# A Mamba-2 mixer with a gated LoRA FFN on one core: expert product as three float32r terms, and the order of sums, gate, first x tiles and last output

## The diff under test

The expert product becomes three float32r terms: ScalarE rounds hw and B to their high parts, VectorE subtracts hw's two halves behind the convolution of C, GpSimd subtracts B's. The fourth base product moves ahead of the transposes of hs. Of the loads, that of wdt moves behind the fourth x tile, and its rounding and subtraction move behind the first x tiles and the inverse roots. At a group's end VectorE gates the first half of the last pair too, and GpSimd takes one more low part of the output weights; GpSimd's last two sums of squares wait for VectorE's low part. At the kernel's end both sums of squares stand ahead of every `rest`, `norm` follows three of them instead of five, and the last output tile is made, scaled, added and stored in two halves of 256 columns.

```diff
-                 + [("base", m, FF_BANKS[m]) for m in range(3)]
+                 + [("base", m, FF_BANKS[m]) for m in range(4)]
                  + [("hT", f, f) for f in range(2)]
-                 + [("base", 3, FF_BANKS[3])]
@@ sync: loads
-            sp.dma_start(xin[:, 0, :], d["x"][0]).then_inc(s_x[0], 16)
-            sp.dma_start(wdt[:, :], d["wdt"]).then_inc(s_wd, 16)
-            for m in range(1, NC):
+            for m in range(NC):
                 sp.dma_start(xin[:, m, :], d["x"][m]).then_inc(s_x[m], 16)
+                if m == 3:
+                    sp.dma_start(wdt[:, :], d["wdt"]).then_inc(s_wd, 16)
@@ gpsimd, prologue (the two lines of wdtl move behind the loop of the inverse roots)
+            pool.wait_ge(s_bh, 1)
+            pool.tensor_tensor(btl[:, :], bt[:, :], bth[:, :], ALU.subtract).then_inc(s_bh, 1)
             ahead_low(2)
@@ tensor, prologue
             def ffn_(m):
+                pe.wait_ge(s_hw, 1 + m // CH)
                 if m == 0:
-                    pe.wait_ge(s_hw, 2)
-                    pe.wait_ge(s_bt, 32)
-                return pe.matmul(bank("ffn", m), hwT[:, m * P:(m + 1) * P], bt[:, :], start=False, stop=True)
+                    pe.wait_ge(s_bh, 2)
+                t = slice(m * P, (m + 1) * P)
+                for i, (ht, wt) in enumerate(split_terms(hwh[:, t], hwl[:, t], bth[:, :], btl[:, :])):
+                    mm = pe.matmul(bank("ffn", m), ht, wt, start=False, stop=i == 2)
+                return mm
@@ scalar, prologue
-            hi(0, wdth, wdt, s_wd)
...
+                if m == 3:
+                    hi(0, wdth, wdt, s_wd)
...
+            act.wait_ge(s_bt, 32)
+            act.copy(bth[:, :], bt[:, :]).then_inc(s_bh, 1)
@@ vector, prologue
             convolve(1)
+            for f in range(2):
+                dve.wait_ge(s_hh, f + 1)
+                dve.tensor_tensor(hwl[:, f * HALF:(f + 1) * HALF], bank("hT", f), hwh[:, f * HALF:(f + 1) * HALF],
+                                  ALU.subtract).then_inc(s_hw, 1)
             silu(1)
@@ mixer
-        OW_POOL = 5
+        OW_POOL = 6
@@ gpsimd, group
                 if not first:
+                    need(pool, ow_lo_dve, g, NP - OW_POOL, 1)
                     add_sq(g, NP - 1, 0, 1)
                     add_sq(g, NP - 1, 1, 1)
...
                     if p + 1 == NP:
-                        gate(g, p, 0)
-                        need(pool, ow_lo_dve, g, NP - OW_POOL)
+                        low_out(g, OW_OWN + 1)
@@ gpsimd, end
+            need(pool, ow_lo_dve, G, NP - OW_POOL, 1)
             add_sq(G, NP - 1, 0, 1)
+            add_sq(G, NP - 1, 1, 1)
             pool.wait_ge(fin_in[0], 32)
-            for m in range(2):
-                rest(m)
-            add_sq(G, NP - 1, 1, 1)
-            for m in range(2, 5):
+            for m in range(3):
                 rest(m)
             norm(G, 1)
-            for m in range(5, NC):
+            for m in range(3, NC):
                 rest(m)
@@ tensor, end
+            def output_halves(g, m):
+                need(pe, g_lo, g, m + 2)
+                need(pe, out_added, g, 2)
+                for f in range(2):
+                    cols = slice(f * HID // 2, (f + 1) * HID // 2)
+                    for p in range(NP):
+                        for i, (gt, wt) in enumerate(split_terms(g_high(m)[:, p * P:(p + 1) * P], g_low(p, m),
+                                                                 ow_high(p), ow_low(p))):
+                            mm = pe.matmul(bank(f)[:, cols], gt, wt[:, cols], start=p == 0 and i == 0,
+                                           stop=p == NP - 1 and i == 2)
+                    did(mm, out_made if f else half_made)
...
-            for m in range(1, NC):
+            for m in range(1, NC - 1):
                 output(G, m, 1, True)
                 if m == 3:
                     variance(G, 1)
+            output_halves(G - 1, NC - 1)
@@ vector, group
                 low_first(g, slice(FRONT if last else 0, NP - 1), 1)
-                if last:
-                    low_out(g, OW_POOL)
                 combine(g, NP - 1, 0)
-                for p in range(OW_POOL + last, NP - 1):
+                gate_last(g, 0)
+                for p in range(OW_POOL, NP - 1):
                     low_out(g, p)
@@ vector, end: tile 7 in two halves; sync stores each half by itself
+            for f in range(2):
...
+                did(dve.scalar_tensor_tensor(acc[:, part], bank(f)[:, cols], rs[:, m:m + 1],
+                                             g2_end[:, m, cols], ALU.mult, ALU.mult), out_added)
+                need(dve, out_added, G - 1, m + 1 + f)
+                dve.tensor_tensor(th[:, part], acc[:, part], oacc[:, m, cols], ALU.add).then_inc(fin_add[0], 1)
```

More of the change, by code:

```diff
@@ L87, in prologue @@
         ff = late("ff", [P, NC, HID])
-        hwT, reset = late("hwT", [P, L]), late("reset", [P, L])
+        hwh = late("hwh", [P, L], F32R)
+        hwl = nc.alloc_sbuf_tensor_at("hwl", [P, L], F32R, offset=place[0])
+        reset = late("reset", [P, L])
+        bth, btl = wdth, wdtl
         hs = late("hs", [P, NC, E_ * R_])
@@ L108, in prologue @@
         s_ra, s_rt, s_rx = sem("ra_out"), sem("route"), sem("route_exp")
-        s_hw = sem("hwT_out")
+        s_hh, s_hw, s_bh = sem("hwT_hi"), sem("hwT_lo"), sem("bt_split")
         s_ff, s_th, s_f2 = sem("ff_sum"), sem("ff_tanh"), sem("ff_done")
@@ L191, in _ @@
                 pool.memset(iot[:, e:e + 1], float(e)).then_inc(s_const, 1)
-            pool.wait_ge(s_hi, 1)
-            pool.tensor_tensor(wdtl[:, :], wdt[:, :], wdth[:, :], ALU.subtract).then_inc(s_lo, 1)
             for b, hb in enumerate(LN_PARTS):
@@ L200, in _ @@
                     pool.tensor_tensor(shift[:, hb], shift[:, hb], rstd[:, hb], ALU.mult).then_inc(s_rstd, 1)
+            pool.wait_ge(s_hi, 1)
+            pool.tensor_tensor(wdtl[:, :], wdt[:, :], wdth[:, :], ALU.subtract).then_inc(s_lo, 1)
             pool.wait_ge(s_hi, 2)
@@ L393, in _ @@
                 made(act, "hT", f)
-                act.copy(hwT[:, f * HALF:(f + 1) * HALF], bank("hT", f)).then_inc(s_hw, 1)
+                act.copy(hwh[:, f * HALF:(f + 1) * HALF], bank("hT", f)).then_inc(s_hh, 1)
             tanh_conv(1)
@@ L620, in mixer @@
         g_hi, g_lo = sem("g_hi", NC + 1), sem("g_lo", NC + 1)
-        front_hi, front_lo = sem("front_hi"), sem("front_lo")
+        front_hi, front_lo, half_made = sem("front_hi"), sem("front_lo"), sem("half_made")
         out_made, out_added = sem("out_made", NC), sem("out_added", NC)
@@ L761, in _ @@
             sp.dma_start(x_end, d["x"].rearrange("m p f -> p m f")).then_inc(fin_in[0], 16)
-            for m in range(NC):
+            for m in range(NC - 1):
                 sp.wait_ge(fin_add[0], m + 1)
                 sp.dma_start(d["out"][m], th[:, sl(m % 2)]).then_inc(fin_st[m % 2][0], 16)
-            for i in range(2):
-                sp.wait_ge(fin_st[i][0], 16 * NC // 2)
+            for f in range(2):
+                cols = slice(f * HID // 2, (f + 1) * HID // 2)
+                sp.wait_ge(fin_add[0], NC + f)
+                sp.dma_start(d["out"][NC - 1][:, cols], th[:, HALF + cols.start:HALF + cols.stop])\
+                    .then_inc(fin_st[1][0], 16)
+            sp.wait_ge(fin_st[0][0], 16 * NC // 2)
+            sp.wait_ge(fin_st[1][0], 16 * NC // 2 + 16)
         @block.gpsimd
@@ L1398, in combine, with gate_last @@
                 did(dve.tensor_tensor(y[:, h, old], bank(7)[:, old], y[:, h, old], ALU.add), y_done)
[L1400 to L1404, removed]
+            def gate_last(g, h, back=0):
+                need(dve, y_done, g, 2 * NP - 1 + h, back)
+                need(dve, z_done, g, 2 * NP - 1 + h, back)
+                need(dve, gated, g, 2 * NP - 2 + h, back)
+                did(dve.tensor_tensor(gT[:, NP - 1, sl(h)], y[:, h, :], zb[:, (NP - 1) % 2, sl(h)], ALU.mult), gated)
             def low_out(g, p):
@@ L1446, in group @@
                     combine(g, NP - 1, 1, 1)
-                    gate_last(g, 1)
+                    gate_last(g, 1, 1)
                     low_g(g, 3, 1)
@@ L1515, in _ @@
             combine(G, NP - 1, 1, 1)
-            gate_last(G, 1)
+            gate_last(G, 1, 1)
             low_g(G, 3, 1, FRONT)
@@ L1535, in _ @@
                 dve.tensor_tensor(th[:, sl(m % 2)], acc[:, sl(m % 2)], oacc[:, m, :], ALU.add).then_inc(fin_add[0], 1)
+            m = NC - 1
+            dve.wait_ge(fin_rest[0], 2 * NC)
+            dve.wait_ge(fin_st[1][0], 16 * (m // 2))
+            for f in range(2):
+                cols = slice(f * HID // 2, (f + 1) * HID // 2)
+                part = slice(HALF + cols.start, HALF + cols.stop)
+                if f:
+                    need(dve, out_made, G, NC, 1)
+                else:
+                    dve.wait_ge(half_made[0], 1)
+                dve.wait_ge(fin_add[0], m - 1)
+                did(dve.scalar_tensor_tensor(acc[:, part], bank(f)[:, cols], rs[:, m:m + 1],
```

(3 more changed lines are left out.)

## The computation

```python
xn = layernorm(x)                                  # 1024 x 512
# mixer: 8 groups of 16 heads, 64 wide, state 128, chunks of the kernel: 128 tokens
gate, xBC, dt = split(xn @ in_proj_w.T)
xs, B, C = split(silu(causal_conv4(xBC) + conv_b))
y = ssd(xs, -exp(A_log), B, C, D, softplus(dt + dt_bias))
g = y * silu(gate)
g = g * rsqrt(mean_of_group(g * g) + eps) * norm_w # a group has 1024 channels
s = g @ out_w.T
# ffn: LoRA experts, 2 of 8 per token
combine = topk2_softmax(xn @ W_router.T)           # 1024 x 8
hw = (xn @ A.T) * combine                          # 1024 x (8 experts x 16)
ffn = xn @ W_base.T + b_base + 2 * hw @ B          # "expert product": hw @ B, contraction 128
out = x + s * silu(ffn)
```

## Baseline

| | before |
|---|---|
| median of 3 runs | 1653.59 us (1652.83 to 1654.24) |
| the profiled execution's own time | 1654.57 us |
| its span in the trace | 1652.9 us |
| granted TensorE clock | 0.999 |
| TensorE (PE) busy | 1632.0 us, 99% |
| VectorE (DVE) busy | 1357.7 us, 82% |
| ScalarE (ACT) busy | 1176.1 us, 71% |
| GpSimd (POOL) busy | 1004.3 us, 61% |

### Profiler output for the unedited kernel

One profiled execution on the slowest core, in us unless ns is written; L12 is line 12 of the kernel. 1 busy time (PEld: TensorE's weight loads), 2 busy tenths in 40 slices (PEclk: granted clock), 3 DMA queues, 4 the chain that ended last, 5 costly groups with the idle time before them and its releaser, 6 DMA issues.

```text
span 1652.9 us, 28825 instructions
## 1 busy us (share of the span) xinstructions
PE 1632.0 (99%) x9912; PEld 1368.3 (83%) x9912; DVE 1357.7 (82%) x2231; ACT 1176.1 (71%) x2464; POOL 1004.3 (61%) x745
## 2 busy tenths in 40 slices
PE   7999999999999999999999999999999999999997
PEld 6788888888888888888888888888888888888886
DVE  7779984899849998499876998589984999849996
ACT  5379963799638994499836897379963899549981
POOL 3058861588516884188823787158861688417887
PEclk9999999999999999999999999999999999999999
DMA  3252321222122221223113222132212222122231
GB/s 128 81 199 81 101 66 50 92 96 91 52 83 90 84 84 40 102 90 97 53 39 122 90 92 70 38 110 96 91 52 79 91 86 84 39 102 78 95 136 52
DMA packets 78401, 140.58 MB, mean 85 GB/s; under 512 B 18096, under 2 KB 20144, under 8 KB 77104
## 3 DMA queue, kind: packets, MB, share of 16 engines
q1 hardware_dynamic: 78256, 138.73, 25.4%
HBM read 132.41 MB, written 6.30 MB: 84 GB/s over the span
## 4 chain that ended last, share of the span: by engine, by line
PE 72%; DVE 7%; ACT 6%; issue 5%; POOL 4%; DMA 0%; ACTq 0%; DVEq 0%; POOLq 0%
PE ps L913 38%; PE ps L942 14%; PE ps L1024 6%; PE ps L1035 5%; PE ps L1013 5%; PE ps L999 3%; ACT lm L1137 2%; DVE acc L1317 2%; POOL sqa L805 1%; ACT lm L1145 1%; DVE gT_r L1421 1%; DVE lm L1384 1%; PE ps L981 1%; POOL gT L796 1%; POOL lm L789 1%
## 5 line engine op out<-in xcount | busy, mean ns | idle before, releaser
L913 PE MATMUL ps<-xnT_hi_r,wh 128*128 128x512 f32 x1128 | 464.1, 411 | 0.3 <-PEq L48 0.3
L913 PE MATMUL ps<-xnT_hi_r,wl 128*128 128x512 f32 x1128 | 441.8, 392 | 0.0
L913 PE MATMUL ps<-xnT_lo_r,wh 128*128 128x512 f32 x1128 | 440.2, 390 | 0.0
L1137 ACT ACTIVATE lm<-cb,sTg 128x128 f32<-128x128 f32 x1024 | 325.7, 392 | 115.4 <-PE ps L942 115.0
L781 POOL TENSOR_TENSOR xdl<-xdt,sTg 128x512 f32<-128x512 f32 x128 | 161.2, 1260 | 279.9 <-issue 210.0
L1317 DVE SCALAR_TENSOR_TENSOR acc<-ps,cpar,acc 128x1023 f32<-128x1023 f32 (+2 forms) x213 | 272.7, 1280 | 26.0 <-ACT acc L1117 21.0
L913 PEld LDWEIGHTS ps<-xnT_hi_r,wl 128*128 128x128 f32 x1128 | 211.7, 188 | 48.1
L775 POOL TENSOR_TENSOR wl<-wraw,wh 128x512 fp32r<-128x512 f32 x140 | 181.4, 1296 | 107.0 <-ACT wh L1110 107.0
L913 PEld LDWEIGHTS ps<-xnT_hi_r,wh 128*128 128x128 f32 x1128 | 212.5, 188 | 38.0 <-issue 1.9
L913 PEld LDWEIGHTS ps<-xnT_lo_r,wh 128*128 128x128 f32 x1128 | 212.9, 189 | 37.2
L805 POOL TENSOR_TENSOR sqa<-sqa,sqb 128x512 f32<-128x512 f32 x112 | 189.3, 1693 | 81.0 <-ACT sqb L1150 65.3
(11 more groups left out here) (215 smaller groups left out, 3061.3 us busy)
## 6 DMA issues: line engine op xcount, KB each, us to landing
cb<-cum_rows SPq DMA_DIRECT2D x128, 512.0 KB, 3.8
wraw<-wt_in SPq DMA_DIRECT2D x144, 256.0 KB, 3.3
ow<-owt_in SPq DMA_DIRECT2D x8, 2048.0 KB, 7.7
xin<-x_in SPq DMA_DIRECT2D x8, 256.0 KB, 4.9
ffn_factor<-ff SPq DMA_DIRECT2D x8, 256.0 KB, 2.0
xnT_lo<-ffn_factor SPq DMA_DIRECT2D x1, 2048.0 KB, 8.8
xnT_hi<-x_in SPq DMA_DIRECT2D x1, 2048.0 KB, 15.3
out<-th SPq DMA_DIRECT2D x8, 256.0 KB, 2.0
```

The lines of the kernel that those rows point to most:

```text
L913: mm = pe.matmul(bank(proj_bank(n, h)), wt[:, n % 3, k * P:(k + 1) * P], xt[:, k, sl(h)], start=i == 0, stop=i == 3 * KT - 1)
L1137: i = act.activation(lm[:, 2 * h + a, chunk(c)], cb[:, a, chunk(cc)], ACT.Relu, bias=sT[:, 0, cc, 2 * p + a:2 * p + a + 1], scale=-1.0)
```

## Forecast, written ahead of the run

TensorE was taken to bound the kernel almost everywhere, 99% of the span busy. Gains of 1.2 (expert product), 0.7 (start) and 5 us (end) sum to 6.9, less 0.4 for new waits: 1647.1 us, range 1644.5 to 1650.5.

## On the chip

Run time stayed within half a per cent, up by 0.13%.

| | before | after |
|---|---|---|
| median | 1654.05 us (22 runs beside the change) | 1656.41 us (1654.85 to 1657.39, 22 runs) |
| ratio | | 1.0013, 95% interval 1.0008 to 1.0019 |
| span of the profiled execution | 1652.9 us | 1655.2 us |
| VectorE busy | 1357.7 us | 1368.6 us |
| GpSimd busy | 1004.3 us | 999.9 us |

The change makes the kernel slower by 0.13%, where a gain of about 6.5 us was forecast. The traces are of one execution each; these two took about 0.5 us more than their medians. First the lines of after that answer to rows 1, from the timeline of the prologue (start, duration in us, engine, line, count, [idle before]).

What follows compares the result with a forecast made beforehand.

Steps and rivals of the forecast that it cites:

- At the seven group boundaries: Group ends: TensorE waits for nothing there, so the moved gate and sums gain nothing; counted as 0.
- The named way to a slower kernel: Seven boundaries: VectorE's added gate or GpSimd's added wait and low part hold TensorE 1.5 us each, 10.5 in all, giving 1657.6.
- Expert product: Prologue: three float32r products take 0.69 us against 0.86 for one float32 product; eight tiles save 1.4 us.
- the moved base product keeps TensorE fed: Prologue: VectorE's two subtractions delay its later work about 1.4 us, but TensorE has work; only 0.2 us taken off.
- Start: Prologue: second x tile no longer 0.83 us late behind wdt's load, so first transposes and dependents start 0.7 us earlier.
- End: Last group and output: the 2.29 us wait for the second sum of squares goes; span ends at 1647.7 against 1652.9, 5 us gained.
- so the end comes to follow TensorE: Kernel's end: with norm at about 1629, TensorE finishes at 1644.1, then a half tile scaled, added and stored takes about 3.3 us.

## Review

### Why the prediction was wrong

The forecast was 1647.1 us, a gain of about 6.5; the kernel took 1656.41 where before took 1654.05. The main cause is that VectorE is held while GpSimd works on SBUF. The change put operations of GpSimd beside busy stretches of VectorE at every group boundary (3.1 us, by putting that part back alone: 1653.29) and in the prologue (2.9 us, by moving two subtractions of GpSimd, and the rounding that one of them needs, alone: 1653.49). With both mended, VectorE and GpSimd keeping the work that the change gave them at the boundaries and only GpSimd's old stand-still back (it waits for VectorE's low parts of the output weights ahead of a sum of squares), the kernel took 1648.80 us, 0.9972 of before. At the very end the change left GpSimd's own list to set the end (2.9 us, by cutting that list short alone: 1653.53). There the two engines also hold each other, but that run shortened the list and thinned the collisions at once, so it doesn't show how much each is worth.

The rule behind it is in the Trainium skill, "SBUF — State Buffer", section "Who interferes with whom": a VectorE instruction with two SBUF inputs contends with a GpSimd instruction that reads SBUF, and the one that comes second waits for the whole of the first. The trace agrees: VectorE's 0.69 us gate took 1.67 and ended 0.55 us after GpSimd's subtraction beside it (627.87 against 627.32), while its combine with one input in PSUM (`y<-xc,dn,ps`) took 0.74 beside another of these subtractions, as it does when GpSimd stands still.

Point by point:

- "At the seven group boundaries TensorE waits for nothing now, so the moved gate and sums gain nothing there; I count 0." This term missed by the most: seven boundaries cost 3.4 us in the trace. No wait of TensorE says nothing of how close VectorE is to causing one. Before, VectorE had 0.42 us to spare there. The change's removal of GpSimd's 1.94 us stand-still let a sum of squares hold VectorE's low part 6 for 1.78 us instead of 0.68, besides the gate held to 1.67. The named way to a slower kernel (VectorE's added gate, or GpSimd's added wait and low part, hold TensorE up at each boundary) had the right place and a size three times too large, 1.5 us a boundary against 0.5. A kernel slower by over 0.2% was given 1 chance in 20, and one within 0.2%, which is what came, 0.11.
- Expert product, 8 x 0.17 = 1.4 us saved: nearly right, 0.14 a tile measured, 1.1 in all. What failed was that the two subtractions of VectorE were taken as its whole price, on the ground that the moved base product keeps TensorE fed. GpSimd's subtraction of B's low part, not counted, held a subtraction in VectorE's chain for dt by 0.97 us; everything behind it in VectorE's list came later, and TensorE's transposes of the running sums waited 1.79 us for that list. Before, they had started 0.14 us behind VectorE's convolution, so there was no slack to take a delay.
- Start, 0.7 us gained because the second x tile no longer waits behind the load of wdt: wrong in sign. VectorE did have the first inverse root's input 0.8 us earlier, but ScalarE's table load of 1.28 us, which had run at 0.80 us while it waited for wdt, now ran at 6.75 behind the wait for the root, so the first transposes came at 9.00 instead of 8.51. That alone costs nothing that was measured (with the table loaded early the kernel took 1656.51); what counts is that wdt's subtraction, moved to 13.80, held the scaling of a tile by 0.95 us, one of the two holds whose removal gave 2.9 us.
- End, 5 us gained: 1.8 came. TensorE's wait of 2.29 us for the second sum of squares did go, and the inverse root came as early as forecast once the 4.1 us of delay that the kernel carried into its last group are taken off: ready at 1633.5, 1629.4 without them. The step "so the end comes to follow TensorE" failed: TensorE's last product is done at 1648.7, but five rests instead of three now stand behind the root, alternating with VectorE's additions, and the last is ready only at 1651.1; VectorE waits 1.15 us for it. The sum had no term for these rests. An estimate from the trace: a rest ahead of the root takes 2.6 us, so five from 1633.5 would be ready at about 1646.6, ahead of TensorE; the other 4.5 us are operations that took 1.6 to 2.2 us instead of 1.3 beside VectorE's. With the second operation of each rest cut to one column, the end did follow TensorE.

### What to carry to other kernels

When an operation moves between VectorE and GpSimd, or a wait that keeps them apart moves, count for each stretch how many GpSimd operations will run beside two-input operations of VectorE: a collision cost VectorE 0.6 to 1.1 us here. At the group's end, delaying one GpSimd operation only moved the collision to the next operation of VectorE (1657.60 us, no gain); in the prologue, moving two to stretches where nothing of VectorE was held gave 2.9 us. A wait that looks idle on GpSimd can be what protects the critical engine. Before counting a boundary as zero because the bounding engine does not wait there, read the slack of the engine that feeds it: here 0.42 us.

### What the runs showed of the hardware

- ScalarE's automatic table load stands where its first activation is, and may stand behind that activation's waits: with a copy waiting for a load first, the table load ran at 0.80 us; with a scaling that waits for GpSimd first, at 6.75, behind the wait, though nothing else kept ScalarE busy. Why the first did not wait too was not tried. The Trainium skill, "ScalarE: Activation LUTs", section "What ACT_TABLE_LOAD costs", gives about 1283 ns for the load; 1.28 us here agrees.
- VectorE's tensor_scalar with a single SBUF tensor (128x512, float32, and two scalars for each token) was held beside a subtraction of GpSimd too: 1.50 us instead of 0.55.
- The first products of dt ran at steps of about 0.43 us for a while, then at 0.23, though the granted clock of these stretches reads 1.00, the 2.4 GHz level, both times: until about 18.9 us in the kernel before and until about 20.6 in the changed one, where TensorE had stood 0.78 us for a tile. That wait does not decide it: in the kernel that only delayed GpSimd's low part 5 at the group's end, with the same prologue, TensorE stood as long and ran at 0.23 from 18.6 us on. Executions of the same prologue differ by up to 1.2 us at the first group. What sets it was not tried.
